# Opening of a fused two-layer kernel: a new order, and tile 0's layer-1 products in unsplit fp32

**Profile.** One profiled execution on the slowest core, in us unless ns is written; L12 is line 12 of the kernel. 1 busy time (PEld: TensorE's weight loads), 2 busy tenths in 40 slices (PEclk: granted clock), 3 DMA queues, 4 the chain that ended last, 5 costly groups with the idle time before them and its releaser, 6 DMA issues.

```text
span 364.6 us, 8418 instructions
## 1 busy us (share of the span) xinstructions
PE 358.2 (98%) x2783; PEld 344.3 (94%) x2783; DVE 224.2 (61%) x858; ACT 125.9 (35%) x367; POOL 173.1 (47%) x136
## 2 busy tenths in 40 slices
PE   8999999999999999999999999999999999999996
PEld 5588999999999999999999999999999999999995
DVE  4877746664765666566556656664665666466555
ACT  1646223332442333243234323333332333333331
POOL 4297443554445255345525525543552544455440
PEclk9999999999999999999999999999999999999999
DMA  7956431332333133233213233321333332011101
GB/s 279 368 204 169 174 118 56 91 115 86 115 115 115 29 115 104 98 115 115 94 49 105 97 115 115 115 66 58 106 115 115 115 101 75 7 54 58 59 29 58
DMA packets 20030, 39.07 MB, mean 107 GB/s; under 512 B 6000, under 2 KB 6672, under 8 KB 20016
## 3 DMA queue, kind: packets, MB, share of 16 engines
q1 hardware_dynamic: 20016, 38.90, 32.6%
HBM read 29.97 MB, written 8.91 MB: 107 GB/s over the span
## 4 chain that ended last, share of the span: by engine, by line
PE 88%; POOL 4%; issue 3%; DVE 2%; ACT 1%; DMA 1%; DVEq 0%; POOLq 0%; ACTq 0%
PE ps_out L380 36%; PE ps_out L394 23%; PE ps_out L417 12%; PE ps_mix L431 7%; PE ps_conv L318 7%; PE ps_out L403 2%; POOL yT L927 1%; POOL xb L933 1%; POOL k_sums L963 1%; POOL base_bias L971 1%; DMA pack<-in_pack 1%; POOL k_sums L960 0%; DVE cw_wide L692 0%; PE ps_conv L442 0%; PE ps_out L438 0%
## 5 line engine op out<-in xcount | busy, mean ns | idle before, releaser
L380 PE MATMUL ps_out<-wa,yT 128*128 128x392 f32 x756 | 152.0, 348 | 0.2 <-DVE x L833 0.2
L380 PEld LDWEIGHTS ps_out<-wa,yT 128*128 128x128 f32 x756 | 130.2, 188 | 4.6 <-issue 2.5
L394 PE MATMUL ps_out<-wb,yT 128*128 128x256 f32 x756 | 100.9, 283 | 0.5 <-DVE wb L674 0.5
L394 PEld LDWEIGHTS ps_out<-wb,yT 128*128 128x128 f32 x756 | 95.0, 191 | 0.7 <-issue 0.7
L927 POOL TENSOR_TENSOR yT<-y_raw,yT 128x512 fp32r<-128x512 f32 x31 | 41.0, 1324 | 108.8 <-ACT yT L547 108.8
L938 POOL TENSOR_TENSOR base_bias<-passed,bias 128x512 f32<-128x512 f32 x31 | 39.9, 1287 | 61.3 <-ACT passed L594 61.3
L547 ACT ACTIVATE hwT<-ps_out 128x128 fp32r<-128x128 f32 x60 | 16.6, 277 | 124.5 <-PE ps_out L403 124.5
L417 PE MATMUL ps_out<-lb_w,hwT 128*128 128x256 f32 x384 | 59.2, 289 | 0.4 <-ACT hwT L547 0.4
L417 PEld LDWEIGHTS ps_out<-lb_w,hwT 128*128 128x128 f32 x384 | 52.1, 189 | 0.8 <-ACT hwT L547 0.6
L933 POOL TENSOR_TENSOR xb<-x_tok,bias 128x512 f32<-128x512 f32 x32 | 41.2, 1289 | 9.3 <-DMA bias<-in_bias 9.3
L774 DVE MAX8 top<-ps_out 128x8 f32<-128x8 f32 x64 | 10.9, 170 | 45.9 <-issue 44.5
(11 more groups left out here) (88 smaller groups left out, 295.8 us busy)
## 6 DMA issues: line engine op xcount, KB each, us to landing
x_win<-in_x_win SPq DMA_DIRECT2D x32, 512.0 KB, 3.4
x_tok<-in_x_tok SPq DMA_DIRECT2D x32, 256.0 KB, 2.6
out<-res SPq DMA_DIRECT2D x31, 256.0 KB, 2.1
wa_raw<-in_wa SPq DMA_DIRECT2D x2, 784.0 KB, 7.3
wb_raw<-in_wb SPq DMA_DIRECT2D x2, 512.0 KB, 8.7
lb_raw<-in_lb SPq DMA_DIRECT2D x2, 256.0 KB, 9.0
bias<-in_bias SPq DMA_DIRECT2D x2, 256.0 KB, 9.4
scratch<-mix_nat SPq DMA_DIRECT2D x1, 512.0 KB, 3.1
```

Source lines behind the costliest of these rows:

```text
L380: last = mm(out_banks(y, t)[:, 0, 0:AR + DH], features(y, t, dp)[:, k, :], wa[y][:, wp, k, :], start=(n == 0 and k == 0), stop=(n == len(S ...
L394: last = mm(out_banks(y, t)[:, 1, OUT], features(y, t, dp)[:, k, :], wb[y][:, wp, k, :], start=(n == 0 and k == 0), stop=False, skip_group ...
```

**Starting point.**

- median of 3 runs: 366.87 us (366.77 to 367.55)
- the profiled execution's own time: 366.5 us
- its span in the profile: 364.6 us
- TensorE (PE) busy: 358.2 us, 98%
- VectorE (DVE) busy: 224.2 us, 61%
- ScalarE (ACT) busy: 125.9 us, 35%
- GpSimd (POOL) busy: 173.1 us, 47%
- granted TensorE clock: 0.999

**Computes.**

```python
def ffn(y, W_base, b_base, W_router, A, B):        # both layers; y is [tokens, 512]
    logits = y @ W_router.T                        # 8 experts
    w = top-2 weights of logits, the rest zero     # sums to 1 per token
    h = einsum('td,erd->ter', y, A)                # rank 16 per expert
    lora = einsum('ter,te,eor->to', h, w, B) * 2.0
    return y @ W_base.T + b_base + lora

y0 = conv1d(x, weight, groups=4, taps=9) + cond @ c_weight.T + bias
x  = x + ffn(y0, layer 0)
att = softmax(gelu(gelu(cond @ W0 + b0) @ W1 + b1) @ W2 + b2)
y1 = einsum('boi,bih->boh', att @ kernels, x) + att @ bias_k
x  = x + ffn(y1, layer 1)
```

**Modification.**

- The widened copy `cw_wide` goes from VectorE to ScalarE. The filler products ahead of the first convolution go from 6 and 4 to 4 and 2.
- The low halves of `wa` of layer 0 go from VectorE to GpSimd.
- `mixing_matrices(1)` runs right behind `mixing_matrices(0)`, and `mixing_copy(1)` right behind `mixing_copy(0)`.
- Tile 0 of layer 1: ScalarE copies the mixed features to `x1b_last` in fp32, and `first_product_raw` and `second_product_raw` take them with the raw weights. The split of `wa`, `wb` and `lb` of layer 1 comes behind them. The column sums come behind the first of these products.
- VectorE: the low half of `wb` of layer 0 comes ahead of `middle(0)`; `gate(0, 0)` ahead of `conv_out(1, 1)`; `conv_out(4)` behind `gate(1, 1)`.
- The loads of `lb` and `bias` of layer 1, of window 3 and of the second token tile are issued behind the store of the mixing matrices, and `lb` of layer 0 behind `kern` and `bk`. On GpSimd `form_xb(1)` comes ahead of `base_bias`.

```diff
@@ -256,19 +256,15 @@
             sp.dma_start(pack[:, FIRST_PACK:], d["pack"][:, FIRST_PACK:]).then_inc(l_pack, 16)
             sp.dma_start(wa_raw[0][:, :, :], d["wa0"]).then_inc(l_wa[0], 16)
             load_x_opening(1)
-            sp.dma_start(lb_raw[0][:, :], d["lb0"]).then_inc(l_lb[0], 16)
             sp.dma_start(kern_sb[:, :], d["kern"]).then_inc(l_kern, 16)
             sp.dma_start(bk_sb[:, :], d["bk"]).then_inc(l_kern, 16)
+            sp.dma_start(lb_raw[0][:, :], d["lb0"]).then_inc(l_lb[0], 16)
             sp.dma_start(wb_raw[0][:, :, :], d["wb0"]).then_inc(l_wb[0], 16)
             load_tok(0)
             sp.dma_start(bias[0][:, :], d["bias0"]).then_inc(l_bias[0], 16)
             sp.dma_start(wa_raw[1][:, :, :], d["wa1"]).then_inc(l_wa[1], 16)
             sp.dma_start(wb_raw[1][:, :, :], d["wb1"]).then_inc(l_wb[1], 16)
             load_x_opening(2)
-            sp.dma_start(lb_raw[1][:, :], d["lb1"]).then_inc(l_lb[1], 16)
-            sp.dma_start(bias[1][:, :], d["bias1"]).then_inc(l_bias[1], 16)
-            load_x_opening(3)
-            load_tok(1)


             sp.wait_ge(mix_zero, 1)
@@ -277,6 +273,10 @@
                 sp.dma_start(mix[n * C:(n + 1) * C, n, :],
                              mix_nat[n:n + 1, :].rearrange("p (i o) -> p i o", o=C)).then_inc(mix_first, 16)
             sp.dma_start(d["scratch"], mix_nat[:, :]).then_inc(mix_stored, 16)
+            sp.dma_start(bias[1][:, :], d["bias1"]).then_inc(l_bias[1], 16)
+            sp.dma_start(lb_raw[1][:, :], d["lb1"]).then_inc(l_lb[1], 16)
+            load_x_opening(3)
+            load_tok(1)
             load_x_opening(4)
             sp.wait_ge(mix_stored, 16)
             for j in range(SPT):
@@ -358,13 +358,29 @@
                 if k == KT - 1:
                     last.then_inc(s["base"][0], 1)

+            def first_product_raw():
+
+                pe.wait_ge(l_wa[1], 16)
+                pe.wait_ge(mix_nat_ready, 2)
+                pe.wait_ge(s["yh"][1], 1)
+                pe.wait_ge(s["yl"][1], 1)
+                for k in range(KT):
+                    last = mm(ps_out[1][:, 0, 0:AR + DH], x1b_last[:, k * P:(k + 1) * P], wa_raw[1][:, k, :],
+                              start=(k == 0), stop=(k == KT - 1), skip_group_check=True)
+                last.then_inc(s["ar"][1], 1)
+
+            def second_product_raw():
+                pe.wait_ge(l_wb[1], 16)
+                for k in range(KT):
+                    last = mm(ps_out[1][:, 1, OUT], x1b_last[:, k * P:(k + 1) * P], wb_raw[1][:, k, :],
+                              start=(k == 0), stop=False, skip_group_check=True)
+                last.then_inc(s["base"][1], 1)
+
             def first_product(y, t, before_low=None):

-                opens = isinstance(t, int) and t == 1 - y
+                opens = isinstance(t, int) and t == 1
                 if opens:
                     pe.wait_ge(wa_hi[y], 2)
-                    if y == 1:
-                        pe.wait_ge(mix_nat_ready, 2)

                 if not (y == 1 and isinstance(t, int) and t == LAST):
                     need(pe, s["x1"] if y == 0 else s["out"], t)
@@ -384,7 +400,7 @@

             def second_product(y, t, before_low=None):

-                if isinstance(t, int) and t == 1 - y:
+                if isinstance(t, int) and t == 1:
                     pe.wait_ge(wb_hi[y], 1)
                     pe.wait_ge(wb_lo[y], 1)
                 for n, (dp, wp) in enumerate(SPLITS):
@@ -441,13 +457,13 @@

                 return mm(ps_t0[:, g * N:(g + 1) * N], cw_wide[:, g * P:(g + 1) * P], condT, start=True, stop=True)

-            keep_busy(6)
+            keep_busy(4)
             pe.wait_ge(l_cond, 16)
             pe.wait_ge(cw_ready, 1)
             for g in range(GROUPS):
                 last = biases_product(g)
             last.then_inc(cb_mm, 1)
-            keep_busy(4)
+            keep_busy(2)

             def kernel_scores():
                 pe.wait_ge(mlp_act, 2)
@@ -507,21 +523,22 @@
             conv(1)
             mixing_biases()
             mixing_matrices(0)
+            mixing_matrices(1)
             second_product_0(range(0, 2))
             pe.wait_ge(cb_ready, 1)
             turn_hw(0, 0)
             second_product_0(range(2, KT))
             b_product(0, 0)
-            mixing_matrices(1)

             first_product(0, 1)
             second_product(0, 1)
             conv(2)
             mix_product(0)
+            turn_hw(0, 1)
+            first_product_raw()
             column_sums_product()
-            first_product(1, 0, before_low=lambda: turn_hw(0, 1))
             b_product(0, 1)
-            second_product(1, 0)
+            second_product_raw()

             stages(pe, step)

@@ -619,6 +636,10 @@
                 pass_bias(t)

             nc.scalar.preload_act_table(ACT.Gelu)
+            act.wait_ge(l_cond, 16)
+            copy(cw_wide[:, :].rearrange("p (g o c) -> p g o c", o=PH, c=CG),
+                 cw_sb.rearrange("p (g c) -> p g c", c=CG).unsqueeze(2).to_broadcast([P, GROUPS, PH, CG])
+                 ).then_inc(cw_ready, 1)
             act.wait_ge(l_pack, 16)
             act.wait_ge(mlp_mm, 1)
             nc.scalar.activation(hid[:, 0, :], ps_opening[:, 0:N], ACT.Gelu, bias=b0_sb).then_inc(mlp_act, 1)
@@ -627,29 +648,31 @@
             probabilities()
             high_wa_part(0, FIRST_KS)
             high_wa_part(0, LAST_KS)
+            weigh(0, 0)
             high_lb(0)
-            weigh(0, 0)
             high_wb(0)

             def mixing_copy(q):
                 act.wait_ge(mixk_mm, q + 1)
                 copy(*mixing_half(q)).then_inc(mix_nat_ready, 1)
             mixing_copy(0)
+            mixing_copy(1)
+            turned_hw(0, 0)
             high_y(1, 1)
-            turned_hw(0, 0)
-            high_wa_part(1, FIRST_KS)
-            mixing_copy(1)
-            high_wa_part(1, LAST_KS)
-            high_wb(1)

             weigh(0, 1)
-            turned1(0)
-            save_sums()
-            pass_bias(0)
+            act.wait_ge(s["mix"], 1)
+            copy(x1b_last[:, 0:DH], ps_mix[:, 0:DH]).then_inc(s["yh"][1], 1)
+            copy(x1b_last[:, DH:D], ps_mix[:, DH:D]).then_inc(s["yl"][1], 1)
             turned_hw(0, 1)
             high_y(2, 2)
+            save_sums()
             weigh(1, 0)
+            pass_bias(0)
+            high_wa_part(1, FIRST_KS)
+            high_wa_part(1, LAST_KS)
             high_lb(1)
+            high_wb(1)
             pass_bias(1)
             stages(act, step)

@@ -688,12 +711,8 @@
                                        op1=ALU.subtract).then_inc(lb_lo[y], 1)

             v.memset(zeros[:, :].bitcast(F32), 0.0).then_inc(zeros_ready, 1)
-            dve.wait_ge(l_cond, 16)
-            v.tensor_copy(cw_wide[:, :].rearrange("p (g o c) -> p g o c", o=PH, c=CG),
-                          cw_sb.rearrange("p (g c) -> p g c", c=CG).unsqueeze(2).to_broadcast([P, GROUPS, PH, CG])
-                          ).then_inc(cw_ready, 1)
-
             def biases():
+                dve.wait_ge(l_cond, 16)
                 dve.wait_ge(cb_mm, 1)
                 v.tensor_tensor(conv_bias[:, :, :].rearrange("p t (n g) -> p g (t n)", g=GROUPS),
                                 ps_t0[:, :].rearrange("p (g x) -> p g x", g=GROUPS),
@@ -859,43 +878,41 @@
                     result(t - 2)
                 turned1(t - 1)
                 if isinstance(t, int) and t == 2:
+                    low_wb(1)
                     conv_out(3, 0)
-                    conv_out(4, 1, ps_conv[1])
                 elif has(2):
                     conv_out(t + 2, (slot + 2) % UNROLL, ps_conv[slot])
                 turned_hw(0, t)
                 choose(1, t - 1, between=lambda: middle(t))
                 gate(1, t - 1)
+                if isinstance(t, int) and t == 2:
+                    conv_out(4, 1, ps_conv[1])

             biases()
             conv_out(0, 0)
             dve.wait_ge(l_pack, 16)
             scores()
             probabilities()
-            low_wa_part(0, FIRST_KS, 1)
             turned_probabilities()
+            choose(0, 0)
+            gate(0, 0)
+            conv_out(1, 1)
             low_lb(0)
-            choose(0, 0)
-            conv_out(1, 1)
-            gate(0, 0)
-            low_wa_part(0, LAST_KS, 2)
             turned_hw(0, 0)
             mixing_biases()
+            low_wb(0)
             middle(0)
-            low_wb(0)

             choose(0, 1)
-            low_wa_part(1, FIRST_KS, 1)
             gate(0, 1)
-            low_wa_part(1, LAST_KS, 2)
-            turned1(0)
             conv_out(2, 2)
             turned_hw(0, 1)
-            low_wb(1)
             choose(1, 0)
             middle(1)
             gate(1, 0)
+            low_wa_part(1, FIRST_KS, 1)
             low_lb(1)
+            low_wa_part(1, LAST_KS, 2)
             stages(dve, step)

             choose(0, LAST)
@@ -952,6 +969,10 @@

```

(9 more changed lines are left out.)

**Outcome.** Change in run time: +0.57%.

| | before | changed |
|---|---|---|
| median of 8 runs each, measured side by side | 367.69 us (366.77 to 368.93) | 369.54 us (368.75 to 371.26) |
| the profiled execution's own time, and its span | 366.5, 364.6 us | 371.11, 369.3 us |
| TensorE busy | 358.2 us | 360.4 us |

The ratio of the times is 1.0057 with a 95% interval of 1.0039 to 1.0075: the kernel is slower by 1.4 to 2.8 us. The execution that was profiled is one of the slowest of the changed kernel's eight (371.11 against a median of 369.54), and the one of before (366.5) was faster than all eight beside it, so the two spans stand further apart (4.7 us) than the medians (1.85 us). That has to be kept in mind whenever the two traces are subtracted.

What follows compares the result with a forecast made beforehand. TensorE, nearly always busy, was taken as the bound, so only its work or waits count. Opening -0.3, tile 0 +0.8 and late split +1.1 summed to +1.6 us: 368.4 us, range 366.0 to 370.2.

Steps and rivals of the forecast that it cites:

- the gain of the opening: Before tile 1's first product: quicker bias copy, fewer fillers and no wait for gated features; 0.3 us left after give-back.
- the late split: Layer 1's weight split lands in front of tile 2, ahead of copies its first LoRA product needs: stall of about 1.1 us.
- The fillers and the quicker copy: Opening: widened copy about 0.7 us on ScalarE instead of 1.78, four fillers fewer; first convolution about 1.3 us sooner.
- The wait for the gated features: Opening: TensorE's 0.57 us wait goes, because the router chain no longer stands behind the split of the weights.
- The exposed sum: Bank-emptying sum before tile 1's product, no longer covered by the second mixing product; product starts at 19.6 us against 19.93.
- the low split of wb: VectorE, ahead of the sum that empties tile 1's banks: 2.28 us beside a busy GpSimd.
- Tile 0 costs more: Layer 1: fp32 passes +0.5 us (392 columns) and +0.3 (256), copy wait +0.5, wb-split wait of 0.49 gone; together +0.8.
- The wait for the copied features: Tile 0 of layer 1: TensorE has only one transpose to do while ScalarE copies the mixed features, +0.5 us.
- the adding up: Whole kernel: opening -0.3, tile 0 +0.8, late split +1.1, sum +1.6 us, so 368.4 us.

**Why the prediction came out near, with one cause missed.**

The prediction was 368.4 us, 1.6 us over the 366.87 us of then; measured was 369.54 us, 1.85 us over the 367.69 us beside it. The ratio of 1.0057 puts the loss at 2.1 us (1.4 to 2.8). Direction and size held, but the gain of the opening and both costs were put too low, and one cause was missing.

**The main cause.** The change loses 3.5 us in three places and wins 1.1 us (by the traces) to 1.6 us (by what is left of the measured 1.85) back in the first 25 us. The losses: 1.16 us for tile 0's unsplit products (from its mixing product to tile 1's, 10.83 us against 9.67 with the split out of the way); 1.3 us for the late split of layer 1's weights, which holds the first LoRA product of that layer (13.52 us against 12.24 for the next stretch, with VectorE's late start out of the way); and 1.04 us over the loop (307.35 us against 306.31), because one instruction of VectorE starts late, by 0.36 us in the first round of three tiles and by 0.12 us in each of the next seven. With the split moved into idle time and one dummy instruction added to VectorE, and the unsplit tile kept, the kernel took 0.9994 (0.9975 to 1.0013) of the time of before: so those two causes are together at least as large as the whole measured loss. With only the unsplit tile and the late split, in the old order, it was slower by a ratio of 1.0062; with only the new order, 0.9995.

**The opening: said to leave 0.3 us of gain, worth about 1.1 us.** The mechanism was mis-sized. The fillers and the quicker copy were to start the convolution 1.3 us sooner, and the sum that empties tile 1's banks was to take most of that back. In the traces the convolution started 0.6 to 1.1 us sooner (5.89 to 6.36 us against 6.94). In the two traces compared nothing was won (24.94 against 24.92 us at tile 0's mixing product), but there TensorE's clock rose at 7.70 us in the changed kernel and at 5.25 us in the one before. The moment differs between executions: in the five traces of the new order (a sixth had TensorE wait 1.48 us for its first weights) the clock rose at 5.48, 6.26, 6.53, 7.60 and 7.70 us, and the mixing product came at 23.93, 24.25, 24.40, 24.90 and 24.94 us, 0.45 us later for each us. At 5.25 us that line gives 23.8 us, so at the same clock the new order is worth about 1.1 us, an estimate from these traces.

The kernel with only the new order bears it out: it lost 1.03 us in the stretch behind and was no slower (0.9995). For the five kernels with the new order and the unsplit tile, the losses in their traces less the measured differences leave 1.0 to 2.1 us, with 0.7 us or more of uncertainty in each. What is above 1.1 us stays open; the old order, traced a second time, had the mixing product at 27.07 us, with the clock up at 6.83 us and waits of 1.46 us for the gated features and 0.62 us for the mixing matrix.

The wait for the gated features went as forecast. The exposed sum cost 1.10 us, and of that the low split of wb ahead of it, which took 1.21 us and not 2.28, explains only about 0.3 us (the LoRA product ended at 19.09 us, the sum began at 19.41); the sum itself was most of the gap.

**Tile 0 costs more: said 0.8 us, measured 1.16.** The passes cost what the rows said (2.87 us for the 392 columns, 1.89 for the 256). The wait for the copied features was 0.73 us, not 0.5. With the column sums put back in that gap the stretch shortened by 1.0 us, and the kernel was no faster (1.0067), because the split then held TensorE for 2.18 us: a gap in front of a later limit is worth nothing.

**The late split: said 1.1 us, measured 1.3.** The mechanism was right. The trace of the change alone shows only 0.83 us, as the sum for tile 1 had been 0.44 us late just ahead of it and had hidden the rest.

**The step that failed is the adding up: it had no term for the loop.** The forecast took the 29 tiles behind the opening as unchanged since no line of them was. The loop's sum on VectorE starts 0.13 us behind the GpSimd result that releases it in the kernel before, and 0.26 us in the changed one. One 0.06 us memset far ahead of it, in idle time, put it back to 0.13 us and took 1.0 us off the median (1.0017 against 1.0057 of the kernel before, with intervals that do not meet). Three traced kernels whose VectorE program has 449 instructions, waits included, show the late start (the changed one, the one with the column sums first, the one with the split of layer 1's weights moved into idle time); the five with 450 to 452 don't. The last of the three, built again with the memset added, is the closest pair: the loop took 307.37 us without it and 306.28 us with it. Why the place matters is open: the late instruction is the 205th of the 449, and no run moved it by more than three. The Trainium skill (Advanced Engine Details and Errata, ISA Cache) says that a line of the instruction cache holds 256 instructions. All eight programs have such a border within their loop, and the late instruction isn't at it, so the border does not tell the late programs from the others.

That the time came out near the forecast is partly luck: a gain underrated by 0.8 to 1.3 us was met by a missing 1.04 us and by 0.56 us of terms sized too small.

**What to carry to other kernels.**

Where TensorE is 98% busy, price a move by what stands behind it on the engines that feed the next stage: work that is put off lands in front of somebody, and here ScalarE and VectorE had 3 us of idle time for it just before. Fill a gap only after looking for the next wait behind it. Before two openings are subtracted, see when the clock rose in each: here that hid a gain of 1.1 us. And compare the loop's round in both traces even if the loop was not edited: an instruction more or less ahead of it shifted the start of one in it, which over nine rounds was as large as the effects that the change was about; one run with a dummy instruction told it from the rest.

**What the runs showed of the hardware.**

- A VectorE instruction in a loop started 0.26 us behind its releaser instead of 0.13, with nothing else different around it, in the three programs with 449 VectorE instructions and in none of the five with 450 to 452: 0.1 us a round. One added memset ahead of the loop switched it off, in two kernels; why is open.
- TensorE's clock rose at 5.13 to 7.70 us after the start in eight traces, with nearly the same work ahead of it: the same short fp32 passes took 0.42 us each until then and 0.27 us after, and the 16 passes of the first convolution 1.09 to 1.74 us with identical code. The record of the granted clock begins only at the rise, so the views read 1.00 for the slow stretch too.
- In one trace the granted clock fell to 0.50 from 12.0 to 15.4 us, after TensorE had waited 1.48 us for the first weights' load; eight passes over 392 columns took 4.43 us there instead of 2.88.
- VectorE's split of `wa` took 0.97 us alone and up to 2.03 us with GpSimd busy on tensors in SBUF.
- The last store of one of eight traces landed 1.2 us later than in the rest.
